# Routed FFN: up products and gating of five experts made during the threshold search, and kept

## What was changed

A unit is now one of 32 numbers (expert, block). For the first 20 units, those of five experts, the up products, SiLU, multiplication and split are issued ahead of and between the search's rounds, and the split hidden values stay in SBUF. TensorE's up products are issued in halves of six matmuls, gate half first: 1 before the logits are turned, 5 before the turn of the asked affinities, 2 before the rounds, 3 after the count matmul of each of nine rounds, 1 in the tenth, 1 beside the tie counts, and 3 after the kept table is turned. For these units ScalarE copies the linear half out of PSUM and GpSimd multiplies; for the other 12, VectorE multiplies from PSUM as before. Early units use three pairs of PSUM banks. Behind the search the up products of the 12 late units are interleaved with the 32 down products, which have four PSUM banks in place of two. All down weights are kept in SBUF. The loops are unrolled, the running threshold is a column of the table that the maximum is taken over, some constants are made earlier, and the first experts' weights are split during the normalization.

```diff
--- before.py
+++ after.py
@@ -248,9 +248,11 @@
         if logits:
             logits.pe(pe, NBLK - 1)
 
-    def act(self, act, logits=None, beside=None):
+    def act(self, act, logits=None, beside=None, after_std=None):
         act.wait_ge(self.s_var, 1)
         act.activation(self.std[:, :], self.mv[:, :, 1], ACT.Sqrt, bias=self.c["eps"][:, 0:1]).then_inc(self.s_std, 1)
+        if after_std:
+            after_std()
         for n in range(NBLK):
             cols = slice(n * BLK, (n + 1) * BLK)
...
-        self.out = psum[4]
+        self.out = psum[out]
...
+    E1 = 5
+    EARLY = E1 * NBLK
+    UNITS = EX * NBLK
+        kept_h = Split(pool, "kept_hiddenT", [P, E1, N])
+        SB = 3
+        work = pool.sb("silu_and_hidden", [P, 2 * SB, BLK])
+        sil, hidden_f = work[:, 0:SB, :], work[:, SB:, :]
+        norm = NormAll(pool, x, psum, consts, work[:, 0:4, :].rearrange("p (i b) c -> p i (b c)", i=2), xT)
 
...
-        w2 = [Split(pool, f"w2_{j}", [P, D]) for j in range(2)]
+        w2 = Split(pool, "w2", [P, EX, D])
...
-        passed, best = pool.sb("passed", [R, TRIALS]), pool.sb("best_passed", [R, 1])
+        passed = pool.sb("floor_and_passed", [R, 1 + TRIALS])
...
+        pO = psum[0:4]
+        EARLY_PAIRS = [(4, 6), (5, 7), (0, 1)]
+        LATE_PAIRS = EARLY_PAIRS[0:2]
+        def pair(u):
+            return EARLY_PAIRS[u % 3] if u < EARLY else LATE_PAIRS[(u - EARLY) % 2]
+        def user_before(u):
+            users = [v for v in range(u) if pair(v) == pair(u)]
+            return users[-1] if users else None
+        def hT(u):
+            e, blk = u // NBLK, u % NBLK
+            cols = slice(blk * BLK, (blk + 1) * BLK)
+            if u < EARLY:
+                return kept_h.hi[:, e, cols], kept_h.lo[:, e, cols]
+            return late_h.hi[:, u % 2, :], late_h.lo[:, u % 2, :]
+        def late_plan():
+            stored = list(range(EARLY))
+            plan, downs = [], []
+            def down(u):
+                plan.append(("down", u))
+                downs.append(u)
+            def down_stored(following):
+                u = [v for v in stored if (not downs or v % NBLK != downs[-1] % NBLK) and v % NBLK != following][0]
+                stored.remove(u)
+                down(u)
+            down_stored(None)
+            down_stored(None)
+            for i in range(UNITS - EARLY):
+                u = EARLY + i
+                plan.append(("up", u))
+                if i:
+                    down(u - 1)
+                some = 1 + i % 2
+                for k in range(some):
+                    down_stored(u % NBLK if k == some - 1 else None)
+            down(UNITS - 1)
+            assert not stored and len(downs) == UNITS
+            assert all(p % NBLK != q % NBLK for p, q in zip(downs, downs[1:]))
+            return plan, {u: i for i, u in enumerate(downs)}
+        PLAN, DOWN_AT = late_plan()
+        BEFORE_TURN, BEFORE_ASKED, BEFORE_ROUNDS, A_ROUND = 1, 5, 2, 3
...
+        def wait_hidden(eng, u):
+            if u < EARLY:
+                eng.wait_ge(s_hp, u + 1)
+            else:
+                eng.wait_ge(s_hf, u - EARLY + 1)
...
+                def hidden_lo(u):
+                    pl.wait_ge(s_hh, u + 1)
+                    hi, lo = hT(u)
+                    take_rest(pl, lo, hidden_f[:, u % SB, :], hi).then_inc(s_hT, 1)
+                def hidden(u):
+                    pl.wait_ge(s_si, u + 1)
+                    pl.wait_ge(s_li, u + 1)
+                    if u >= SB:
+                        pl.wait_ge(s_hT, u - SB + 1)
+                    pl.tensor_tensor(hidden_f[:, u % SB, :], sil[:, u % SB, :], linear[:, u % SB, :],
+                                     ALU.mult).then_inc(s_hp, 1)
+                def next_weights(u):
+                    e = u // NBLK + 1
+                    if u % NBLK == 0 and 2 <= e < EX:
+                        cut(e)
+                cut(0)
+                cut(1)
+                for u in range(EARLY):
+                    hidden(u)
+                    if u:
+                        hidden_lo(u - 1)
+                        next_weights(u - 1)
+                for u in range(EARLY - 1, UNITS):
+                    hidden_lo(u)
+                    next_weights(u)
             @block.scalar
             def _(act):
+                def cut(e):
+                    j = e % 2
+                    act.wait_ge(s_w1[j], e // 2 * 16 + 16)
+                    act.wait_ge(s_w2[j], e // 2 * 16 + 16)
+                    if e >= 2:
+                        act.wait_ge(s_h, (e - 1) * NBLK)
+                    act.copy(w1[j].hi[:, :, :], raw_w1[j][:, :, :]).then_inc(s_ch[j], 1)
+                    act.copy(w2.hi[:, e, :], raw_w2[j][:, :]).then_inc(s_ch[j], 1)
+                def first_weights():
+                    act.activation(warm[:, :], consts["eps"][:, :], ACT.Sigmoid)
+                    cut(0)
                 act.wait_ge(s_w, 64)
                 act.wait_ge(s_gz, 1)
                 act.copy(wgate.hi[:, :, :], raw_gate[:, :, :]).then_inc(s_gh, 1)
-                norm.act(act, logits)
-                def cut(n, j):
-                    act.wait_ge(s_w1[j], n * 16 + 16)
-                    act.wait_ge(s_w2[j], n * 16 + 16)
-                    if not isinstance(n, int) or n > 0:
-                        act.wait_ge(s_o, (n * UNITS - UNITS + (j + 1) * NBLK) * 2)
-                    act.copy(w1[j].hi[:, :, :], raw_w1[j][:, :, :]).then_inc(s_ch[j], 1)
-                    act.copy(w2[j].hi[:, :], raw_w2[j][:, :]).then_inc(s_ch[j], 1)
-                cut(0, 0)
+                norm.act(act, logits, after_std=first_weights)
+                cut(1)
                 act.wait_ge(s_lc, 1)
                 act.activation(aff[:, :, :], aff[:, :, :], ACT.Sigmoid).then_inc(s_af, 1)
 
-                def unit(n, k):
-                    first = isinstance(n, int) and n == 0 and k < 2
-                    act.wait_ge(s_h, n * UNITS + k + 1)
-                    if not first:
-                        act.wait_ge(s_hf, n * UNITS + k - 1)
-                    act.activation(sil[:, k % 2, :], pV[k % 2][:, :], ACT.Silu).then_inc(s_si, 1)
-                    act.wait_ge(s_hf, n * UNITS + k + 1)
-                    if not first:
-                        act.wait_ge(s_o, (n * UNITS + k - 1) * 2)
-                    act.copy(hT.hi[:, k % 2, :], hidden_f[:, k % 2, :]).then_inc(s_hh, 1)
-                steps(act, unit, cut)
+                def silu(u):
+                    act.wait_ge(s_g, u + 1)
+                    if u >= SB:
+                        wait_hidden(act, u - SB)
+                    act.activation(sil[:, u % SB, :], psum[pair(u)[1]][:, :], ACT.Silu).then_inc(s_si, 1)
+                def linear_half(u):
+                    act.wait_ge(s_h, u + 1)
+                    act.copy(linear[:, u % SB, :], psum[pair(u)[0]][:, :]).then_inc(s_li, 1)
+                def hidden_hi(u):
+                    wait_hidden(act, u)
+                    if u >= EARLY + 2:
+                        act.wait_ge(s_o, 2 * DOWN_AT[u - 2] + 2)
+                    act.copy(hT(u)[0], hidden_f[:, u % SB, :]).then_inc(s_hh, 1)
+                def next_weights(u):
+                    e = u // NBLK + 1
+                    if u % NBLK == 1 and 2 <= e < EX:
+                        cut(e)
+                for u in range(EARLY):
+                    silu(u)
+                    linear_half(u)
+                    next_weights(u)
+                    if u:
+                        hidden_hi(u - 1)
+                hidden_hi(EARLY - 1)
+                for u in range(EARLY, UNITS):
+                    silu(u)
+                    next_weights(u)
+                    hidden_hi(u)
 
             @block.tensor
+                def half(h):
+                    u, c = h // 2, 1 - h % 2
+                    e, blk = u // NBLK, u % NBLK
+                    j = e % 2
+                    if c == 1:
+                        if blk == 0:
+                            pe.wait_ge(s_cl[j], e // 2 * 2 + 2)
+                        if u < 2:
+                            pe.wait_ge(logits.s_c, NBLK - 1 + u)
+                        if user_before(u) is not None:
+                            if user_before(u) < EARLY:
+                                pe.wait_ge(s_li, user_before(u) + 1)
+                            else:
+                                wait_hidden(pe, user_before(u))
+                    bank = psum[pair(u)[c]]
+                    for kk in range(KD):
+                        ins = matmul_split(pe, bank[:, :], w1[j][:, kk, c * F:(c + 1) * F],
+                                           xT[:, kk, blk * BLK:(blk + 1) * BLK], kk == 0, kk == KD - 1)
+                    ins.then_inc(s_g if c == 1 else s_h, 1)
+                def down(u):
+                    q = DOWN_AT[u]
+                    if q == 0:
+                        pe.wait_ge(s_li, EARLY - 2)
+                    if q == 1:
+                        pe.wait_ge(s_wt, 2)
```

(170 more changed lines are left out.)

7 lines of the change are left out of this document (removed).

## The program it belongs to

```python
def _ffn(x, w1, w2):
    h = x @ w1
    x1, x2 = jnp.split(h, 2, axis=-1)
    return x1 * jax.nn.silu(x2) @ w2
...
capacity = max(1, int(CAPACITY_FACTOR * T / E_r))
flat_x = x.reshape(T, D)
shared_sum = jax.vmap(_ffn, in_axes=(None, 0, 0))(flat_x, shared_w1, shared_w2).sum(0)
gate_logits = flat_x @ gate_w + expert_bias
aff = jax.nn.sigmoid(gate_logits)
_, topk_idx = jax.lax.top_k(aff, TOP_K)
mask = (topk_idx[:, :, None] == jnp.arange(E_r)[None, None, :]).any(axis=1)
score = jnp.where(mask, aff, -1.0).T
_, sel_idx = jax.lax.top_k(score, capacity)
kept = jnp.take_along_axis(mask.T, sel_idx, axis=1)
w = jnp.where(kept, jnp.take_along_axis(aff.T, sel_idx, axis=1), 0.0)
inp = flat_x[sel_idx]
out = jax.vmap(_ffn)(inp, routed_w1, routed_w2)
routed_sum = jnp.zeros_like(flat_x).at[sel_idx].add(out * w[:, :, None])
return (shared_sum + routed_sum).reshape(B, S, D)
...
x = x + 0.5 * _L1_ffn_ref(_layernorm(x, axis=-1), ...)
```

## The kernel as it stood

| | before |
|---|---|
| median of three executions | 2710.19 us (2709.78 to 2713.29) |
| span of the profiled execution | 2706.4 us |
| TensorE busy (matmul) | 2288.7 us, 85% |
| VectorE busy | 1774.9 us, 66% |
| ScalarE busy | 1168.6 us, 43% |
| GpSimd busy | 1164.4 us, 43% |
| instructions | 38755 |

### Profiler output for the unedited kernel

The page is one execution under the profiler, slowest core; times in us unless marked ns, Lnnn a source line. Parts: engine busy times, 40 slices in busy tenths (PEclk is TensorE's granted clock), DMA queues, the critical chain, the costliest instruction groups (busy, mean ns, idle before and its releaser), DMA issues. The chain is left out here.

```text
span 2706.4 us, 38755 instructions
## 1 busy us (share of the span) xinstructions
PE 2288.7 (85%) x11844; PEld 1674.6 (62%) x11844; DVE 1774.9 (66%) x3656; ACT 1168.6 (43%) x2343; POOL 1164.4 (43%) x1011
## 2 busy tenths in 40 slices
PE   5999969999999999999699993896677786776498
PEld 3776658888888888888477762783232232323287
DVE  4334257777676777775533326557999989898654
ACT  4333135555554555554432312233545555553132
POOL 4122245666565665663411220342654727274043
PEclk8999979999999999999799997897898889988699
DMA  2000010000000000000100000000000000000001
GB/s 97 1 1 1 1 55 1 3 11 9 1 13 2 9 1 1 1 1 1 66 1 1 1 1 20 18 12 26 0 0 0 0 0 0 0 0 13 12 18 37
DMA packets 26107, 29.88 MB, mean 11 GB/s; under 512 B 5697, under 2 KB 23361, under 8 KB 25938
## 3 DMA queue, kind: packets, MB, share of 16 engines
q1 hardware_dynamic: 25938, 27.73, 3.2%
HBM read 25.63 MB, written 2.10 MB: 10 GB/s over the span
## 5 line engine op out<-in xcount | busy, mean ns | idle before, releaser
L1818 POOL TENSOR_TENSOR mamba_state_times_C<-mamba_state,mamba_C_on_all 128x512 f32<-128x512 f32 x256 | 324.0, 1268 | 299.5 <-DVE mamba_state L2090 288.5
L2090 DVE TENSOR_TENSOR_SCAN mamba_state<-banks,mamba_last_state,mamba_state_input 128x512 f32<-128x512 f32 x256 | 324.4, 1272 | 4.1 <-ACT banks L1954 4.1
L1327 POOL TENSOR_SCALAR attn_prob<-attn_prob,attn_inv_row_sum,attn_step_gate 128x256 f32<-128x256 f32 (+7 forms) x256 | 210.5, 823 | 253.6 <-DVE attn_inv_row_sum L1642 251.3
L1847 PE MATMUL banks<-mamba_state_times_C,all_ident 128*128 128x512 f32 x512 | 290.1, 699 | 28.0 <-POOL mamba_state_times_C L1818 26.1
L103 POOL TENSOR_TENSOR gffn_hiddenT_lo<-gffn_gate_up,gffn_hiddenT_hi 128x512 fp32r<-128x512 f32 x88 | 113.5, 1289 | 444.8 <-ACT gffn_hiddenT_hi L686 444.8
L1553 ACT CAST attn_probT_hi<-banks 128x512 fp32r<-128x512 f32 (+3 forms) x384 | 172.2, 484 | 235.1 <-PE banks L1441 235.1
L1954 ACT ACTIVATE banks<-mamba_delta,mamba_A 128x512 f32<-128x512 f32 x256 | 177.1, 693 | 163.0 <-DVE mamba_state L2090 162.7
L103 DVE TENSOR_TENSOR attn_probT_lo<-banks,attn_probT_hi 128x512 fp32r<-128x512 f32 (+3 forms) x384 | 200.0, 548 | 57.8 <-ACT attn_probT_hi L1553 55.8
L1635 DVE TENSOR_REDUCE attn_row_max<-banks 128x1 f32<-128x256 f32 (+7 forms) x256 | 192.0, 750 | 66.0 <-PE banks L1432 65.4
L1847 PEld LDWEIGHTS banks<-mamba_state_times_C,all_ident 128*128 128x128 f32 x512 | 103.9, 222 | 177.1 <-POOL mamba_state_times_C L1818 103.4
L1545 ACT ACTIVATE attn_prob<-banks,attn_minus_max 128x256 f32<-128x256 f32 (+7 forms) x256 | 192.3, 751 | 38.9 <-DVE attn_minus_max L1637 38.3
(11 more groups left out here) (378 smaller groups left out, 6617.6 us busy)
## 6 DMA issues: line engine op xcount, KB each, us to landing
rffn_w<-in_f_w SPq DMA_DIRECT2D x16, 256.0 KB, 2.7
gffn_raw_w<-in_f_gate_proj_w SPq DMA_DIRECT2D x2, 1408.0 KB, 6.3
gffn_raw_w<-in_f_up_proj_w SPq DMA_DIRECT2D x2, 1408.0 KB, 9.2
gffn_raw_w<-in_f_down_proj_w SPq DMA_DIRECT2D x2, 1408.0 KB, 6.6
all_x<-in_x SPq DMA_DIRECT2D x1, 2048.0 KB, 8.3
attn_wq<-in_at_wq SPq DMA_DIRECT2D x4, 512.0 KB, 4.0
attn_wo<-in_at_wo SPq DMA_DIRECT2D x4, 512.0 KB, 4.0
rffn_w<-in_f_w SPq DMA_DIRECT2D x16, 128.0 KB, 2.5
```

Source lines behind the costliest of these rows:

```text
L1327: pl.tensor_scalar(pr, pr, rden[:, n:n + 1], step_gate[:, b, i, h:h + 1], ALU.mult, ALU.mult).then_inc(s_sp, 1)
L1818: pl.tensor_tensor(hc[:, j % 4, :], h[:, j % 4, :], call[:, j // C % 2, :], ALU.mult).then_inc(s_hc, 1)
L1847: pe.matmul(bankY[j % C][:, :], consts["ident"][:, :], hc[:, j % 4, :], start=False, stop=True, skip_group_check=True).then_inc(s_y, 1)
L2090: dve.tensor_tensor_scan(h[:, j % 4, :], bankA[j % 2][:, :], inp[:, j % 4, :], last[:, j % C, bass.ds(pp * G + j // C, 1)], ALU.mult, ALU. ...
```

## Measured

The kernel now needs 2.4% less time.

| | before | after |
|---|---|---|
| median of four executions | 2710.2 us (2709.78 to 2713.29) | 2647.6 us (2635.21 to 2651.08) |
| ratio, with its 95% interval | | 0.976 (0.9737 to 0.9784) |
| span of the profiled execution | 2706.4 us | 2647.7 us |
| TensorE busy | 2288.7 us | 2292.7 us |
| GpSimd busy | 1164.4 us | 1216.0 us |

What follows compares the result with a forecast made beforehand. VectorE was taken to pace the search, with TensorE mostly idle, and TensorE the rest. Per stage 46.6 - 9.5 - 2 + 3 - 2 = 36 us, 72 us for both: 2638 us, range 2618 to 2662.

Steps and rivals of the forecast that it cites:

- Products out of the full part: Behind the search, 18 more up products of 2.82 us leave, less 4.2 us for three halves: 46.6 us less per stage.
- TensorE takes up the full clock in the search: In the search rounds, three halves were set at 4.24 us, not the 8.5 us of a granted clock staying at 0.50.
- The rival: TensorE stays at clock 0.50 in the search: rounds cost 48 us, halves ahead 11 us, about 2730 us; chance of slower 0.03.
- Ten rounds: Search: three halves in nine of ten rounds make about 4.6 us a round against 3.55, costing 9.5 us.
- 2 us for GpSimd: Search rounds: GpSimd, at 4.65 us of work a round, keeps up only just; charged 2 us.
- Operations leave the chain ahead of the search: Ahead of the weights, weight cuts and two multiplications leave the chain: 3 us gained.
- 2 us for the clock: While eight halves run, the clock is still rising, which may take 2 us.
- From the final counts to the weights: Between the search's final counts and the weights: the forecast's sum has no term for this stretch.
- Behind the search TensorE sets the pace, by little: A late unit with 2.5 down products needs 6.3 us of TensorE and at most 6.1 us of VectorE.

## Looking back

### Why the prediction was right: the products left the full part, and the search paid for them

The prediction was 2638 us, in a range of 2618 to 2662 us; the kernel took 2647.6 us, and went the way forecast. **The main cause of the gain** is that TensorE makes nearly all up products of 18 more units ahead of and in the search, where it would otherwise be mostly idle: from the weights to the last addition the second routed stage went from 134.7 to 86.0 us, 48.7 us less, and the first from 134.4 to 85.9 us. **The main cause of what was missing** is that VectorE's small operations on SBUF operands waited for GpSimd, which the change made busy nearly all through the search: the ten rounds took 52.3 us, and 43.1 us with nothing changed but that the seven trial bits lay in PSUM.

- *Products out of the full part: 46.6 us less a stage.* Measured 48.7 us in the second stage and 48.5 in the first. TensorE is full there before and after (20.00 us busy in 20) at a granted clock of 1.00, so columns could be counted. No run takes the rest of the new order (four PSUM banks for the down products, all down weights kept) away by itself; the count of columns leaves some 2 us for it.
- *TensorE takes up the full clock in the search and does not stay at 0.50.* Right: 1.00 for the three windows from 2490 to 2520 us. The rival, that the half clock would eat the gain and give 2730 us, did not come. It showed in small where TensorE had run dry: after 7 us without work, up matmuls follow each other at 0.43 us instead of 0.24, for about a dozen of them, with a granted clock of 0.72 in that window.
- *Ten rounds: 9.5 us more for the three halves, 2 us for GpSimd.* This step missed. They took 15.0 us more (52.3 against 37.3), not 11.5. The term was both too high and too low. TensorE's part had been set at 4.6 us a round; with the trial bits (and the seven memsets of 0.06 us that fill them) moved to PSUM, and nothing else, all ten rounds take 43.1 us, 5.8 us more than before, some 4.3 us each. The other 9.2 us, against 2 charged, are VectorE's waits for GpSimd and what follows from them on TensorE. The sum had asked only whether GpSimd can keep up with its own work. The shift of seven numbers took 1.63 us in the mean and 9.98 us once a stage, and the kernel that kept it out of GpSimd's way was 10.0 us faster, although the wait then fell on the next operation with two SBUF operands.
- *Operations leave the chain ahead of the search, 3 us, less 2 us for the clock.* This step missed too: instead of shrinking by 1 us, the start of the second stage grew by 2.2 us and that of the first by 0.4. The addition of the two comparison tables, 128x784 with both operands in SBUF, went from 0.97 to 1.95 us in both stages; with VectorE multiplying, and so GpSimd idle there, it took 0.97 us. In the change GpSimd's multiplication beside it was longer too, 1.70 us. The further 1.7 us of the second stage are the clock: there the first logit matmuls followed each other at 0.43 us, with a granted clock of 0.62 from 2470 to 2480 us, while a second profiled execution of the changed kernel, with 0.23 us and a clock of 0.86 there, took 31.9 us for the start of either stage, 0.4 to 0.5 us more than before. So the clock cost about what had been set for it, in one stage of the four; why in that one, no run tells.
- *From the final counts to the weights: put at nothing.* It grew by 1.2 us, from 4.3 to 5.5 us, by the same waits: the addition of the tokens above the threshold to the kept table, 112x128 with both operands in SBUF, took 1.25 us instead of 0.29.
- *Behind the search TensorE sets the pace, by little (6.3 us a unit against VectorE's 6.1).* TensorE does, 20.00 us in 20, but not by little: VectorE is busy 14.69 us of them. The sum had given VectorE's multiplication 1.3 us, and it took 0.69.

So the second stage gained 30.3 us and the first 32.9, where 36 had been forecast for each. That the total came so near is in part luck: within the rounds, TensorE's share was set 3.7 us too high and GpSimd's 7.2 us too low.

Most of the cost of these waits is seen with the trial bits, the tie table and the table of passing tokens all in PSUM: 2620.5 us, a ratio to before of 0.9674 against 0.976, by the medians 26 to 27 us, with GpSimd's work unchanged. That takes away a wait of 1 us a stage that the kernel before had too, and leaves the one of the comparison tables (1.95 us). It may also be had by taking work from GpSimd: with VectorE multiplying the early units out of PSUM (0.69 us against GpSimd's 1.3) and ScalarE's copy gone, the kernel took 2625.8 us. So this part of the change, the multiplication on GpSimd with the copy on ScalarE that it needs, cost about 21 us of what the rest brought; the two were not undone apart.

That VectorE and GpSimd get in each other's way is what the Trainium skill states on its page "SBUF — State Buffer", in "Who interferes with whom": the two share one pair of SBUF ports, taken as an exclusive lock for a whole instruction; a VectorE instruction with two SBUF inputs contends with a GpSimd instruction that reads SBUF, and so does one in a two-port mode, while one with at most one SBUF input outside these modes doesn't. The traces agree in kind: trial operation, shift, threshold, scan and the additions of tables wait, the counts (0.343 us) and the masking from PSUM (0.15 to 0.17 us) never do, and operands in PSUM cure it (0.59 to 0.17 us for the trial operation, 6.45 to 0.42 us for the scan). By an estimate from that page's rule a wait would end within one GpSimd instruction, 1.3 us here; most do, but the waits of 9.98 and 6.45 us passed several of them, and there the measurement decides.

The sign could be read before: in the kernel before, the last operation on the kept table took 1.33 us and the one ahead of it, of the same shape, 0.29 us, and one trial operation of twenty took 1.16 us instead of 0.17. Each stood beside a GpSimd operation.

What stays open: why some waits end at the next boundary between two GpSimd operations and others only when GpSimd has nothing left. With 28 multiplications on GpSimd during the search of the kernel before, each waiting for the one ahead, none passed 1.2 us; that hints at operations ready in GpSimd's queue, but no run here tells it apart.

### What to carry to other kernels

When work is moved to GpSimd beside a serial chain on VectorE, do not ask only whether GpSimd can keep up. List the chain's operations, mark those with two inputs in SBUF, and those like the shift here (SBUF to SBUF), and expect each to wait for GpSimd's operation, however small it is itself. Not every operation on SBUF does: the counts, 0.343 us, and the maximum over eight columns, 0.16 us, never waited here. The sign in the trace is a mean far above the shortest in a group. Put one operand of each in PSUM, or give the work to the engine that reads it from PSUM anyway, and treat the whole chain at once, as a wait taken from one operation moves to the next.

### What the runs showed of the hardware that was not expected

- A VectorE shift of 112x7 int32 from SBUF to SBUF, 0.166 us alone, took 9.98 us beside a row of GpSimd operations of 1.3 us, and a scan, 0.42 us alone, 6.45 us; each went on until GpSimd had run out of work. GpSimd's own operations hardly grew (1.295 to 1.309 us for the low parts).
- Such a wait counts as VectorE's busy time: the window with the long shift shows 9.82 us busy in 10 with 17 instructions.
